# A hybrid attention and feed-forward block: interleaving the two layers' batches, one batch's attention alone in the run-in

**Profiler page.** The page is one execution under the profiler, slowest core; times in us unless marked ns, Lnnn a source line. Parts: engine busy times, 40 slices in busy tenths (PEclk is TensorE's granted clock), DMA queues, the critical chain, the costliest instruction groups (busy, mean ns, idle before and its releaser), DMA issues.

```text
span 1266.6 us, 21241 instructions
## 1 busy us (share of the span) xinstructions
PE 1118.8 (88%) x6552; PEld 783.9 (62%) x6552; DVE 889.5 (70%) x1662; ACT 842.5 (67%) x1989; POOL 441.2 (35%) x280
## 2 busy tenths in 40 slices
PE   2126899898999989899999999999999999999997
PEld 1124567566656756666676666766676676667674
DVE  6997988979788888975665566665655665565542
ACT  1104777676767777686776768677777777677774
POOL 7662847657473756711111111111111111111100
PEclk7556999999999999999999999999999999999999
DMA  3003323232333223223332333233332322333330
GB/s 116 0 0 84 84 61 81 68 83 50 74 83 83 66 58 83 66 65 78 84 72 58 77 83 77 56 83 91 76 70 70 83 72 60 91 84 92 84 92 9
DMA packets 56942, 90.07 MB, mean 71 GB/s; under 512 B 8648, under 2 KB 14800, under 8 KB 56912
## 3 DMA queue, kind: packets, MB, share of 16 engines
q1 hardware_dynamic: 56912, 89.70, 30.2%
HBM read 3.68 MB, written 2.10 MB: 5 GB/s over the span
## 4 chain that ended last, share of the span: by engine, by line
PE 67%; DVE 19%; ACT 6%; issue 6%; DVEq 0%; DMA 0%; POOL 0%; SPq 0%; ACTq 0%; POOLq 0%
PE heads_out L1279 17%; PE turned L1261 13%; PE scores L1253 8%; PE scores L1254 7%; DVE s_o L953 4%; PE misc L1207 4%; PE misc L1209 3%; PE misc L1208 3%; PE side L1315 3%; DVE neg_max L865 3%; ACT probs L659 3%; DVE a_s L918 2%; DVE f_xn L812 2%; PE side L1292 2%; PE misc L1231 1%
## 5 line engine op out<-in xcount | busy, mean ns | idle before, releaser
L865 DVE TENSOR_REDUCE neg_max<-scores 128x1 f32<-128x512 f32 x512 | 347.4, 681 | 268.4 <-PE scores L1254 267.5
L659 ACT ACTIVATE probs<-scores,neg_max 128x512 f32<-128x512 f32 x512 | 355.8, 695 | 101.3 <-DVE neg_max L865 99.5
L665 ACT ACTIVATE probs_t<-turned 128x512 f32<-128x512 f32 x512 | 308.1, 602 | 146.2 <-PE turned L1261 145.0
L1261 PE MATMUL turned<-ident,probs 128*128 128x128 f32 x2048 | 309.7, 274 | 16.1 <-ACT probs L659 15.7
L1261 PEld LDWEIGHTS turned<-ident,probs 128*128 128x128 f32 x2048 | 248.1, 141 | 80.5 <-ACT probs L659 31.6
L1253 PE MATMUL scores<-k_lo,q_rows 128*128 128x512 f32 x512 | 256.5, 501 | 5.8 <-DMA k_twice<-k_hi 5.8
L1279 PE MATMUL heads_out<-probs_t,v_sb 128*64 128x512 f32 x1024 | 236.7, 605 | 0.7 <-ACT probs_t L665 0.7
L531 POOL TENSOR_TENSOR scale_w<-gate,recip 128x512 f32<-128x512 f32 x64 | 67.1, 1048 | 423.6 <-DVE recip L870 423.6
L1254 PE MATMUL scores<-k_twice,q_rows 128*128 128x512 f32 x512 | 203.5, 398 | 0.0
L1279 PEld LDWEIGHTS heads_out<-probs_t,v_sb 128*64 128x64 f32 x1024 | 68.4, 138 | 128.8 <-issue 127.9
L404 POOL TENSOR_TENSOR a_prod<-a_p,s_qkv 128x2048 f32<-128x2048 f32 x27 | 124.7, 4617 | 57.5 <-ACT a_p L685 27.2
(11 more groups left out here) (149 smaller groups left out, 1507.5 us busy)
## 6 DMA issues: line engine op xcount, KB each, us to landing
q_rows<-q_hi SPq DMA_DIRECT2D x128, 256.0 KB, 3.8
k_twice<-k_hi SPq DMA_DIRECT2D x256, 128.0 KB, 2.9
q_rows<-q_lo SPq DMA_DIRECT2D x128, 128.0 KB, 3.7
out_dram<-x_all SPq DMA_DIRECT2D x8, 256.0 KB, 2.4
probs_t<-in_L_ffn_Wkv_dram SPq DMA_DIRECT2D x1, 512.0 KB
x_all<-in_L_attn_a_x_dram SPq DMA_DIRECT2D x1, 256.0 KB, 2.7
probs_t<-in_L_ffn_Wq_dram SPq DMA_DIRECT2D x1, 256.0 KB
wo<-in_L_ffn_Wo_dram SPq DMA_DIRECT2D x1, 256.0 KB
```

Of the source, the lines that this page charges most:

```text
L659: nc.scalar.activation(probs[:, u % 4, :], scores[u % 3][:, :], ACT.Exp, bias=neg_max[:, u:u + 1], accum_out=row_sum[:, u:u + 1]).then_inc ...
L665: nc.scalar.activation(probs_t[:, h % 4, :, t * P:(t + 1) * P], turned[u % 2][:, :].rearrange("p (c q) -> p c q", c=NT), ACT.Copy)\
L865: nc.vector.tensor_reduce(neg_max[:, u:u + 1], scores[u % 3][:, :], AX.X, ALU.max, negate=True)\
L1261: last = nc.tensor.transpose(tile_of(turned[u % 2], c), probs[:, u % 4, c * P:(c + 1) * P], ident[:, :])
```

**Starting point.**

| | before |
|---|---|
| median of three runs | 1267.28 us |
| profiled execution, its own time | 1268.3 us |
| its span in the trace | 1266.6 us |
| TensorE busy | 1118.8 us (88%) |
| VectorE busy | 889.5 us (70%) |
| ScalarE busy | 842.5 us (67%) |
| GpSimd busy | 441.2 us (35%) |

**Task.**

```python
x = x + attn_a(layernorm(x), Wq, Wk, Wv, Wfc)      # per token: softmax over 16 heads x 16 heads, 8 numbers each
x = x + ffn(layernorm(x), Wq, Wkv, Ws, Wo, bo)     # 8 heads of 512x512 attention, gated by the top 3 of 8
x = x + attn_b(layernorm(x), W_qkv, W_out)         # linear attention in buckets of 64 rows, causal over buckets
x = x + ffn(layernorm(x), Wq, Wkv, Ws, Wo, bo)     # the same weights again
```

**Modification.** The order of the 16 feed-forward layers becomes a list that interleaves first and second layers, and the 16 attentions (jobs) are put in the same order. Job j starts in slot 8 of period j-2 and ends in slot 11 of period j-1, so a period holds the end of one job and the beginning of the next; two buffers of `s_qkv` alternate. The run-in holds job 0 whole, and of job 1 only the qkv products, the four score products, their sums and half the softmax; the rest of job 1 stands in slots 0 to 16 of period 0. All loops are unrolled, and all waits are on constants. In the run-in, batch 0's scores and weighted sums are kept in PSUM, the splitting of the feed-forward weights moves ahead of the first products, and the loads are in another order. The second copy of x is gone. Some slots within a period move.

```diff
-        x_all = sb("x_all", [P, 2 * B, NT * C])
+        x_all = sb("x_all", [P, B, NT * C])
-        s_qkv = sb("s_qkv", [P, NT, 3 * C + AH])
-        s_qkv_odd = v_sb
+        s_qkv = sb("s_qkv", [P, 2, NT, 3 * C + AH])
...
+        LAYERS = [(1, 0), (1, 1), (1, 2), (1, 3), (2, 0), (1, 4), (2, 1), (1, 5),
+                  (2, 2), (1, 6), (2, 3), (1, 7), (2, 4), (2, 5), (2, 6), (2, 7)]
+        JOBS = [("a", 0), ("a", 1), ("a", 2), ("a", 3), ("b", 0), ("a", 4), ("b", 1), ("a", 5), ("b", 2), ("a", 6),
+                ("b", 3), ("a", 7), ("b", 4), ("b", 5), ("b", 6), ("b", 7)]
...
-                      13: "scale0", 14: "q3", 16: "gate_t", 17: "k3", 19: "scale1", 21: "xt+",
-                      23: "logits+", 24: "q0+", 26: "k0+", 29: "scale2"}
+                      13: "scale0", 14: "q3", 16: "k3", 18: "gate_t", 19: "scale1", 20: "xt+", 22: "logits+",
+                      23: "q0+", 25: "k0+", 28: "scale2"}
+        MISC_START = ("xt+", "q0+", "k0+", "logits+")
...
+        A_PLAN = dict(norm=8, rstd=9, xn=10, xt=12, qkv=(17, 19, 21, 23), product=(18, 20, 22, 25),
+                      score_sums=(21, 22, 23, 24, 25, 26, 27, 28), softmax=(25, 29), exp=(26, 30), sums=(28, 32),
+                      values=(28, 30, 33, 35), value_sums=(30, 31, 32, 33, 34, 35, 37, 38), recip=36,
+                      normalise=39, ot=40, fc=42, add=43)
+        B_PLAN = dict(norm=8, rstd=9, xn=10, xt=12, qkv=(17, 19, 21, 23), max=25, exp_k=(24, 25), exp=26, softmax=28,
+                      qt=30, ctx=(31, 33, 35), sums=(32, 34, 36), masks=(33, 35, 37), att=(37, 38), att_out=(38, 39),
+                      ot=40, fc=42, add=43)
+        A_SECOND = dict(A_PLAN, norm=None, rstd=None, xn=None, xt=None, qkv=(), product=(), score_sums=(),
+                        softmax=(None, 32), exp=(None, 32), sums=(33, 35), values=(32, 33, 38, 41),
+                        value_sums=(34, 35, 36, 37, 40, 41, 43, 44), recip=42, normalise=44, ot=45, fc=47, add=48)
...
+        def jobs_at(n, u):
+
+            return [(j, 32 * (n - j + 2) + u) for j in (n + 1, n + 2) if 1 <= j < len(JOBS)]
+
+        def scores_of(m, g):
+
+            if m == 0:
+                return scores[g][:, :].rearrange("p (h t) -> p h t", t=AH)
+            return a_s[:, g * 2 * AH:(g + 1) * 2 * AH, :]
+
+        def sums_of(m):
+
+            if m == 0:
+                return heads_out[:, :].rearrange("p (t c) -> p t c", t=NT)
+            return s_o[:, :, :]
...
             def start():
...
+                split_weights()
                 dve.wait_ge(s_xn_ready, 1)
-                a_norm(links, 1, True)
-                a_scores_sum("start", 0, 1)
-                a_softmax("start", links, 0, 0)
+                side_norm(1)
+
+                own_scores()
+                a_scores_sum(0, 3)
+                a_scores_sum(0, 0)
+                a_scores_sum(0, 1)
+                a_softmax(0, 0)
...
-                own_product(links, 0, 1, 3)
-                a_scores_sum("start", 1, 3)
-                a_scores_sum("start", 1, 0)
-                side_add("start", "a", 0, 0)
-                dve.wait_ge(masks_done, 4)
-                f_norm(f_links, 0, True)
-                a_scores_sum("start", 1, 1)
-                a_softmax("start", links, 1, 0)
+                a_scores_sum(1, 0)
+                side_add(0)
+                f_norm(0)
                 f_xn_step(0)
...
-                lower_parts(-1, "xt+")
-                own_product(links, 1, 1, 3)
-                lower_parts(-1, "q0+")
-                a_values_sum("start", 1, 3)
-                a_values_sum("start", 1, 0)
-                lower_parts(-1, "k0+")
+                a_scores_sum(1, 1)
+                lower_parts(0, "xt")
+                a_softmax(1, 0)
+                lower_parts(0, "q0")
+                lower_parts(0, "k0")
+                a_scores_sum(1, 2)
                 max_step(0, 0)
...
             start()
-            period("first", 0, "a", A_AHEAD)
-            with dve.Fori(1, A_PERIODS) as n:
-                period("loop", n, "a", n + A_AHEAD)
-            with dve.Fori(0, B) as m:
-                period("loop", m + B_FROM, "b", m)
-            period("loop", LAST - 1, None, 0)
-            period("last", LAST, None, 0)
-            tail()
+            for n in range(PERIODS):
+                for u in range(UNITS):
+                    slot(n, u)
+            out_step(LAST, NP - 1)
+            wo_step(LAST)
```

More of the change, by code:

```diff
@@ L257, in bass_hybrid_attention_ffn_kernel @@
[L257 to L265, removed]
+        POOL_TILES_FIRST = NT - 1
+        LAYERS = [(1, 0), (1, 1), (1, 2), (1, 3), (2, 0), (1, 4), (2, 1), (1, 5),
+                  (2, 2), (1, 6), (2, 3), (1, 7), (2, 4), (2, 5), (2, 6), (2, 7)]
@@ new lines, in bass_hybrid_attention_ffn_kernel, with plan, norm_slots, runs @@
+        A_THIRD = dict(A_PLAN, xt=16, qkv=(18, 19, 21, 23))
+        def plan(j):
+            if j == 1:
+                return A_SECOND
+            if j == 2:
+                return A_THIRD
+            return A_PLAN if JOBS[j][0] == "a" else B_PLAN
+        def jobs_at(n, u):
+            return [(j, 32 * (n - j + 2) + u) for j in (n + 1, n + 2) if 1 <= j < len(JOBS)]
+        def norm_slots(n):
+            return (16, 18) if n == 0 else (15, 17)
+        def runs(n, task):
+            return not (n == 0 and task[-1] == "-" or n == LAST and task[-1] == "+")
@@ L273, in seq_of, with misc_read @@
             return n, task
[L276 to L294, removed]
+        MISC_ORDER = [seq_of(-1, t) for t in MISC_START] + \
+            [seq_of(n, t) for n in range(PERIODS) for t in MISC_SLOTS.values() if runs(n, t)] + \
+            [seq_of(PERIODS, "scale3-")]
+        def misc_read(s, name):
             if name[0] in "qk":
@@ L316, in pool_products @@
[L316 to L330, removed]
@@ L354, in side_read, with pool_tiles, pool_products, side_steps @@
-        def side_read(layer, n, m, task):
-            if task == "wo-":
-                return f_x_done, n
+        def pool_tiles(m):
+            return POOL_TILES_FIRST if m == 0 else NT
+        def pool_products(m):
+            return m * 2 * NT - (2 if m else 0)
+        def side_steps(j, at):
+            of = plan(j)
+            found = []
+            if at == of["xt"]:
+                found.append("xt")
+            found += [f"qkv{t}" for t, u in enumerate(of["qkv"]) if u == at]
+            if JOBS[j][0] == "b":
+                if at == of["qt"]:
+                    found.append("qt")
+                found += [f"ctx{g}" for g, u in enumerate(of["ctx"]) if u == at]
+                found += [f"att{g}" for g, u in enumerate(of["att"]) if u == at]
+            if at == of["ot"]:
+                found.append("ot")
+            if at == of["fc"]:
+                found.append("fc")
+            return found
@@ new lines, in bass_hybrid_attention_ffn_kernel @@
+        SIDE_ORDER = [(j, t) for j in range(2) for t in ("xt", "qkv0", "qkv1", "qkv2", "qkv3")] + \
+            [(0, "ot"), (0, "fc")]
+        for n_ in range(PERIODS + 1):
+            for u_ in range(UNITS):
+                if n_ and u_ == min(WO_SLOTS):
+                    SIDE_ORDER.append((n_ - 1, "wo"))
+                if n_ < PERIODS:
+                    SIDE_ORDER += [(j_, t_) for j_, at_ in jobs_at(n_, u_) for t_ in side_steps(j_, at_)]
+        OUTPUTS_BEFORE = [sum(1 if JOBS[i][0] == "a" else 2 for i in range(j)) for j in range(len(JOBS))]
@@ L383, in tile_of, with qkv_bank @@
             return ap[:, t * w:(t + 1) * w]
[L385 to L396, removed]
+        def qkv_bank(j, t):
+            if j > 1:
+                return side
+            return (side, scores[2], turned[0], turned[1] if j == 0 else misc)[t]
@@ L601, in _, with side_slot @@
-            with pool.Fori(1, A_PERIODS) as n:
-                period("loop", n, "a", n + A_AHEAD)
-            with pool.Fori(0, B) as m:
-                period("loop", m + B_FROM, "b", m)
-            period("loop", LAST - 1, None, 0)
-            period("last", LAST, None, 0)
-            tail()
+            def side_slot(j, at):
+                layer, m = JOBS[j]
+                of = plan(j)
+                if at == of["rstd"]:
+                    side_rstd_step(j)
+                if layer == "a":
+                    for t, u in enumerate(of["product"]):
+                        if u == at:
+                            a_scores_step(j, t)
+                    for t, u in enumerate(of["values"]):
+                        if u == at:
+                            a_values_step(j, t)
+                else:
+                    for g, u in enumerate(of["masks"]):
+                        if u == at:
+                            for k in range(3 * g + 1, min(3 * g + 4, NB)):
+                                b_mask_step(m, k)
@@ new lines, in _ @@
+            for t in range(2):
+                a_scores_step(0, t)
+                if t == 0:
+                    side_rstd_step(1)
```

(214 more changed lines are left out.)

720 lines of the change are left out of this document (221 added, 499 removed).

**After the run.** Slower: a run takes 6.3% more time than it did.

The changed kernel takes 1346.37 us (median of four runs, 1345.77 to 1347.53) against 1266.47 us before (median of four): a ratio of 1.0632, 95% interval 1.0613 to 1.065. The forecast was 1236 us.

The account below looks back on a forecast made before the run. It took VectorE to bound the run-in and TensorE everything from the first maximum on. 1267 - 30 (run-in) + 7 (displaced work) - 7 (mixing) = 1237; it predicted 1236 us, 8 in 10 between 1221 and 1252.

Parts of the forecast that it names:

- Moved slots and unrolling I count as nothing.: Over the whole kernel, moving instructions to other slots and unrolling the loops was given no cost or gain.
- The run-in 30 us shorter: Up to the first maximum, at 105.8 us before: three shortenings of about 14, 7 and 9 us, together 30 us.
- Batch 0's attention ends: In the run-in, at 63.8 us before: moving the weight split and putting the subtraction in PSUM saves together about 14 us.
- From there to the addition: In the run-in, from batch 0's attention end to the addition at 74.7 us: about 4 us remain of 10.9, 7 less.
- From the addition to the first maximum: In the run-in: 22 us in place of 31.0 without batch 1's products and value sums in between, 9 less.
- The displaced work of batch 1 dearer by 7 us: Job 1's output product moving under TensorE costs about 3 us, period 0's first half filling VectorE about 4.
- the mixing worth 7: Mixing per-token and linear attention halves VectorE's crowding in about nine periods, cutting TensorE's idling: 7 us gained together.
- The strongest way to the other side: New slots make TensorE wait some 2.2 us more in each of 16 periods, 35 us, about 1272 us; slower: 0.05.

**Why the prediction was wrong.**

The main cause of the 79.9 us is the new slots within a period, in two places. First, the linear attention's context and output steps were put where TensorE reaches the one PSUM bank that they share before VectorE or ScalarE has emptied it: with these steps alone in other slots the kernel took 1309.67 us, 36.7 us less. Second, the per-token softmax's subtraction was put where a GpSimd product has just begun: it takes 4.78 us in place of 0.69, holds up the feed-forward maxima behind it, and with it left out as well the kernel took 1261.55 us, another 48.1 us less. Together they are 84.8 us, 4.9 more than the loss. The 48.1 us contain the twelve subtractions' own work, 12 x 0.69 = 8.3 us, and whatever the exponential gains by not waiting for them. So an estimate for the change without the two losses, but with all its work, is 1261.6 to 1269.9 us, level with before within half a per cent and not at the forecast 1236. The run-in's gain of 20.7 us is mostly eaten as well: with both causes out of the way, the first 15 of the 16 periods still take 14.9 us more than before, 6.1 of them in the last of the 15, which held no attention before and now holds the end of one (69.1 us in place of 63.1).

- **"Moved slots and unrolling I count as nothing."** This is the step that failed. For unrolling it holds: with the linear attention's steps in other slots, its periods take 72.7 us in straight-line code, and in loops they took 72.6. For the slots it is off by the 84.8 us. What stands ahead of an instruction in its engine's queue, and what another engine does at that moment, is part of a plan's cost, and the rows that show it were at hand: the same subtraction took 4.35 us in the run-in before, beside a busy GpSimd, and 0.69 in a period. The prediction used the first number for the run-in alone, and did not ask where the plan puts the same instruction twice in each of six periods.
- **The run-in 30 us shorter.** The direction was right, the size 20.7 us. Batch 0's attention ends at 56.4 us in place of 63.8, 7.4 us earlier and not 14: the subtraction and the normalisation did fall to 0.70 and 0.69 us in PSUM, but the weight split kept its 4.44 us, since it met a GpSimd product in its new place too and put off VectorE's first product from 16.6 to 19.6 us, and the normalised x of batch 1 took 6.08 us in place of 1.1. From there to the addition 4.1 us remained (4 were expected). From the addition to the first maximum it was 24.5 us and not 22, with a normalisation of 5.25 us in it, also in place of 1.1. In both terms that missed, the rows show VectorE caught behind GpSimd products; how much of the miss that is was not tried.
- **The displaced work of batch 1 dearer by 7 us, the mixing worth 7.** The forecast put 3 us on the output product that moves under TensorE and 4 on a first half of period 0 that fills VectorE. Period 0 took 90.1 us in place of 76.3; with the linear steps in other slots and the subtraction left out it took 79.4, some 3 us more than before. The end of an attention in the last period but one, 6.1 us, was not in the sum. Mixing was worth nothing: with the layers in the order of before the kernel took 1346.82 us, and without the two losses a period with the end of a linear attention and the beginning of a per-token one and the next, with the end of the per-token one and the beginning of a linear one, take 74.1 + 72.2 = 146.3 us; before, a period with a whole per-token attention and one with a whole linear one took 72.3 + 72.6 = 144.9.
- **The strongest way to the other side** was the new slots making TensorE wait for VectorE or the bank `misc`, 2.2 us more per period, at 1272 us; all that is slower had a chance of 0.05. This came near the mechanism: it was the slots, and TensorE did wait for VectorE and for a shared bank, though `side` and not `misc`. It did not name the collision with GpSimd or the clock, and the size was 99.8 us over 15 periods, 6.7 each.
- **Why the loss is larger than the collision itself.** In each period in which a per-token attention begins, the two subtractions lose 4.1 + 3.3 us (4.78 and 4.03 us in place of 0.69), and the period is some 9 us longer. Part of it goes with the clock: after TensorE waited 2.40 us behind the first of them, its granted clock was 0.52 for the next 7 us, nearly all at the lower of its two levels, 1.2 GHz, and four transposes took 1.11 us in place of 0.60. When the subtraction was left out, TensorE's busy time for the same 6552 matmuls fell from 1151.0 to 1127.1 us, 23.9 of the 48.1 us.
- **Why holding GpSimd back did not help.** With two waits added, so that GpSimd starts a product only after the subtraction, the kernel took 1344.58 us. The subtraction was short, but the product chain (product, sum, subtraction, exponential, value product) has little slack in this plan: the value products came late, VectorE waited 4.08 us for one at its slot, and the next period lost what this one won. With the linear steps in other slots as well, the kernel took 1307.6 us. Letting one value product run ahead on top of that gave 1305.02 us: the loss stayed in the next period, where an instruction of the gate now took 3.26 us in place of 0.17. So that a plan with all the work reaches some 1262 to 1270 us was not shown; the best that the changed kernel reached with all of it is 1305.02.

**What to carry to other kernels.**

When a change moves instructions to other slots, look in the trace for every VectorE instruction with two SBUF operands (or a one-operand one that was seen stretched) and ask which GpSimd instruction stands beside it in the new plan: an instruction of 0.69 us caught behind a product took 4.78, and what waits for it loses too. Where it must stand there, an operand in PSUM took the collision away (the run-in's subtraction took 0.70 us there), while a wait on GpSimd only moved it. And for a bank that several steps share, ask of each step that empties it what else stands in that engine's queue in the same slot: here the emptying steps shared slots with the low parts of q and k, and moving them by a slot or two was worth 36.7 us.

**What the runs showed of the hardware.**

- Not all VectorE instructions are caught by a GpSimd product: reductions (1.21 us) and subtractions with an operand in PSUM (0.68 to 0.70) kept their time beside one; a subtraction with both operands in SBUF took 4.78 us, and one on 8 elements 4.44. Time in which an instruction is held up counts as busy: without twelve such subtractions, 8.3 us of work, VectorE's busy time was 51.1 us less.
- Instructions with a single large operand can be caught too: four normalising instructions together took 6.08 and 5.25 us in place of 1.1, and an addition of 1 to 32 elements 3.26 in place of 0.17. The Trainium skill, "SBUF — State Buffer", section "Who interferes with whom", counts tensor_scalar among those that can take the shared ports, when its operands meet certain conditions. These rows agree.
